# Negated maxima copied into the score banks by ScalarE, exponentials of 1,024 columns, projections in half columns

**Profile.** How to read it: one execution, slowest core, us unless ns; L and a number is a source line. 1 busy time by engine, 2 the same in 40 slices (tenths; PEclk the granted TensorE clock), 3 DMA queues, 4 the chain that set the end, 5 groups by cost and what they waited for, 6 DMA issues and landing times.

```text
span 1744.6 us, 24597 instructions
## 1 busy us (share of the span) xinstructions
PE 1650.6 (95%) x8281; PEld 778.2 (45%) x8281; DVE 1082.2 (62%) x1530; ACT 801.8 (46%) x1613; POOL 1296.8 (74%) x1088
## 2 busy tenths in 40 slices
PE   6977757999999999999999999999999999999997
PEld 6964413444444444444444444444444444444444
DVE  8018845666666666666666666666666666676631
ACT  2323312555555555555555555444444545554452
POOL 1007268688889898988899887787888888977764
PEclk9988878999999999999999999999999999999999
DMA  3004532111111111111111121111111111000002
GB/s 118 0 2 142 172 121 72 45 40 40 40 46 40 40 40 46 40 40 40 46 55 55 55 74 59 51 35 60 62 60 51 58 53 48 6 1 1 13 16 64
DMA packets 64121, 89.31 MB, mean 51 GB/s; under 512 B 5312, under 2 KB 45312, under 8 KB 63488
## 3 DMA queue, kind: packets, MB, share of 16 engines
q1 hardware_dynamic: 64000, 87.79, 16.1%
HBM read 67.32 MB, written 20.45 MB: 50 GB/s over the span
## 4 chain that ended last, share of the span: by engine, by line
PE 85%; DVE 1%; DMA 0%; issue 0%; ACT 0%; SPq 0%; ACTq 0%; DVEq 0%
PE av L1037 27%; PE s_ps L1025 25%; PE mx_ps L989 10%; PE s_ps L1018 7%; PE s_ps L973 7%; PE s_ps L1087 2%; PE s_ps L1045 2%; DVE tops L878 1%; PE s_ps L1051 1%; PE s_ps L997 1%; PE mx_ps L1087 1%; PE s_ps L1075 1%; PE s_ps L1058 1%; PE mx_ps L973 0%; DMA xc<-x2t_dram 0%
## 5 line engine op out<-in xcount | busy, mean ns | idle before, releaser
L878 DVE TENSOR_REDUCE tops<-mx_ps 128x2 f32<-128x1024 f32 x512 | 625.4, 1221 | 399.5 <-PE mx_ps L989 399.3
L1163 ACT ACTIVATE probs<-s_ps 128x512 f32<-128x512 f32 x1024 | 555.7, 595 | 393.4 <-PE s_ps L1025 392.3
L849 POOL TENSOR_TENSOR sum_hi<-sum_hi,probs 128x512 f32<-128x512 f32 x448 | 571.1, 1275 | 152.2 <-ACT probs L1163 141.0
L1025 PE MATMUL s_ps<-q_s,k_s 64*128 64x512 f32 x2048 | 535.1, 590 | 0.0
L1037 PE MATMUL av<-probs,v_sb 128*64 128x512 f32 x2048 | 495.7, 605 | 0.0
L989 PE MATMUL mx_ps<-k_hi,q_hi 64*128 64x512 f32 x1024 | 342.1, 641 | 19.8 <-DVE tops L878 19.8
L903 DVE TENSOR_TENSOR sum_ps<-probs,sum_ps 128x512 f32<-128x512 f32 x448 | 309.5, 691 | 25.5 <-ACT probs L1163 2.3
L1018 PE MATMUL s_ps<-shift_t,pick 64*128 64x512 f32 x1024 | 307.9, 569 | 0.0
L1037 PEld LDWEIGHTS av<-probs,v_sb 128*64 128x64 f32 x2048 | 124.3, 136 | 292.0 <-ACT probs L1163 215.5
L1025 PEld LDWEIGHTS s_ps<-q_s,k_s 64*128 64x128 f32 x2048 | 206.4, 186 | 75.7 <-issue 42.6
L793 POOL TENSOR_TENSOR mixed_v<-xv_c,gates 128x640 f32<-128x640 f32 x128 | 158.4, 1258 | 65.8 <-DMA xv_c<-xv_dram 64.7
(11 more groups left out here) (117 smaller groups left out, 1199.4 us busy)
## 6 DMA issues: line engine op xcount, KB each, us to landing
xc<-x2t_dram SPq DMA_DIRECT2D x60, 512.0 KB, 4.1
xv_c<-xv_dram SPq DMA_DIRECT2D x64, 320.0 KB, 4.3
xv_dram<-tok_sb SPq DMA_DIRECT2D x32, 160.0 KB, 1.8
x_sb<-x SPq DMA_DIRECT2D x4, 1024.0 KB, 7.3
x_dram<-x_sb SPq DMA_DIRECT2D x8, 512.0 KB, 5.3
x2t_dram<-xn_t SPq DMA_DIRECT2D x8, 512.0 KB, 3.8
x<-x_dram SPq DMA_DIRECT2D x32, 128.0 KB, 3.8
out<-y SPq DMA_DIRECT2D x64, 64.0 KB, 2.0
```

Of the source, the lines that this page charges most:

```text
L849: e.tensor_tensor(a, a0, x, ALU.add).then_inc(hi_added, 1)
L878: v.tensor_reduce(tops[:, u % 2, i, c, :], mx_ps[:], AX.X, ALU.max).then_inc(mx_free, 1)
L1025: mm(s_ps[2 * pair_of(g) + h][:], k_s[p % 2][HALVES[h], j * P:(j + 1) * P], q_s[u % SLOTS][HALVES[h], :], start=False, stop=True).then_inc ...
L1163: a(probs[g % PBUF][:, h, :], s_ps[2 * pair_of(g) + h][:], ACT.Exp, scale=SCALE).then_inc(exp_done, 1)
```

**Timings so far.**

- median of 3 runs: 1744.54 us (1743.78 to 1746.1)
- profiled execution: 1746.39 us
- span in its profile: 1744.6 us
- busy: TensorE: 1650.6 us, 95%
- busy: VectorE: 1082.2 us, 62%
- busy: ScalarE: 801.8 us, 46%
- busy: GpSimd: 1296.8 us, 74%
- TensorE's granted clock, mean: 0.980
- `shifts` (L1018), share of the chain that ended last: 7%
- `scores` (L1025) and `product` (L1037), the same: 25% and 27%

**Computes.**

```python
q = (x @ Wq).reshape(b, t, 8, 64)            # 8 heads of 64
k = (x @ Wk).reshape(b, t, 8, 64)
wv = topk_mask(x @ Ws, 2) * sigmoid(x @ Ws)  # 5 experts, 2 chosen, for each head
v = einsum('bthe,btek->bhtk', wv, einsum('btd,edk->btek', x, Wv))
probs = softmax(einsum('bhid,bhjd->bhij', q * 64 ** -0.5, k), axis=-1)
attn = einsum('bhij,bhjd->bihd', probs, v)
out = einsum('bthe,bthk,ekd->btd', topk_mask(x @ Wd, 2), attn, Wo)
return x + out
```

**Change tried.** For all steps but the first block's two, and the second step of a block that follows one with small tasks, the matmul with `pick` is dropped. ScalarE writes the negated maxima into the step's two banks with one copy of 1,024 columns from SBUF (`seed`), issued behind the exponentials of the block before. The scores of such a step wait for that copy and are added to it. The two exponentials of a step become one of 1,024 columns. The maxima are spread over all partitions by eight matmuls with an identity (`spread_shift`) instead of four transposes, and take both banks of a pair. Projections are written in two halves of 64 output columns of the weights. The last addition of a unit on VectorE writes `sum_lo` itself, and ScalarE's copy of it is gone. Some of the output rows' tasks move to other blocks.

```diff
+def seeded(g):
+    n, second = divmod(g, BLOCK)
+    return n > 0 and not (second and BESIDE[g - 1 - BLOCK])
...
                     for k in range(DC):
-                        ins = mm(bank_of(key), w_pair[p % 2][:, k, 0 if what == "k" else 1, :], tokens[:, k, :],
-                                 start=(k == 0), stop=(k == DC - 1))
+                        for half in HALVES:
+                            ins = mm(bank_of(key)[half, :], w_pair[p % 2][:, k, 0 if what == "k" else 1, half],
+                                     tokens[:, k, :], start=(k == 0), stop=(k == DC - 1))
...
-                def turn_shift(u):
-                    bank = shift_bank(u)
+                def spread_shift(u, h):
                     pe.wait_ge(shift_ready, u + 1)
                     for i in range(4):
-                        ins = nc.tensor.transpose(bank[:, i * P:(i + 1) * P],
-                                                  shift[:, u % 2, i].rearrange("p h d -> p (h d)"), ident[:])
-                    ins.then_inc(shift_turned, 1)
+                        ins = mm(shift_banks(u)[:, h, i * P:(i + 1) * P], shift[:, u % 2, i, h:h + 1].to_broadcast([P, P]),
+                                 ident_r[:], start=True, stop=True)
+                    if h:
+                        ins.then_inc(shift_turned, 1)
...
                 def scores(g):
                     u, j = divmod(g, UNIT)
                     p = u // NCH
+                    if seeded(g):
+                        pe.wait_ge(seed_in, seeds(g))
...
                     for step in (g, g + 1):
-                        shifts(step)
+                        if not seeded(step):
+                            shifts(step)
                         scores(step)
...
-                def exponential(g, h):
-                    act.wait_ge(s_full, 2 * g + h + 1)
+                def exponential(g):
+                    act.wait_ge(s_full, 2 * g + 2)
...
-                    a(probs[g % PBUF][:, h, :], s_ps[2 * pair_of(g) + h][:], ACT.Exp, scale=SCALE).then_inc(exp_done, 1)
+                    a(probs[g % PBUF][:], s_pair[pair_of(g)][:], ACT.Exp, scale=SCALE).then_inc(exp_done, 2)
+
+                def seed(g):
+                    act.wait_ge(exp_done, 2 * g - 4 if g % BLOCK else 2 * g)
+                    act.wait_ge(shift_in, g // UNIT + 1)
+                    a(s_pair[pair_of(g)][:], shift_t[g // UNIT % 2][:].bitcast(F32), ACT.Copy).then_inc(seed_in, 1)
...
-                def sums_over(u):
-                    act.wait_ge(lo_added, (UNIT - 1) * (u + 1))
-                    if u:
-                        act.wait_ge(summed_up, u)
-                    a(sum_lo[:], sum_ps[:], ACT.Copy).then_inc(lo_out, 1)
...
                     for step in range(g, min(g + BLOCK, STEPS)):
-                        for h in range(2):
-                            exponential(step, h)
-                sums_over(NU - 1)
+                        exponential(step)
+                    for step in (g + BLOCK, g + BLOCK + 1):
+                        if step < STEPS and seeded(step):
+                            seed(step)
```

More of the change, by code:

```diff
@@ L488 @@
 BLOCK = 2
+CONSTS = 7
 LEAD = 20
@@ L516, in turned_in @@
     u, j = divmod(g, UNIT)
-    if UNIT + 1 <= u < UNIT + 9 and j in (8, 12):
-        return 2 * (u - UNIT - 1) + (j == 12)
+    if UNIT + 1 <= u < UNIT + 9 and j in (8, 10):
+        return 2 * (u - UNIT - 1) + (j == 10)
     if u in (NU - 2, NU - 1) and j in (0, 6, 10):
@@ L524, in projected_in @@
 def projected_in(g):
-    return turned_in(g - BLOCK) if g >= BLOCK else None
+    for lag in (BLOCK, 2 * BLOCK):
+        if g >= lag and turned_in(g - lag) is not None and ((g - lag) % UNIT == 10) == (lag == 2 * BLOCK):
+            return turned_in(g - lag)
+    return None
 PROJECTIONS = {}
@@ L544 @@
         _what.append(("sums", _u - 1))
+    if projected_in(_g) is not None:
+        _what.append(("projected", projected_in(_g)))
     if _u and _j == 4:
@@ L547 @@
     if _j == 12 and _u < NU - 1:
-        _what.append(("shift", _u + 1))
+        _what += [("shift", _u + 1)] * 2
     if turned_in(_g) is not None:
         _what.append(("turned", turned_in(_g)))
-    if projected_in(_g) is not None:
-        _what.append(("projected", projected_in(_g)))
     BESIDE[_g] = _what
@@ L559, in pair_of, with seeds @@
     return (n + second) % 2
+def seeded(g):
+    n, second = divmod(g, BLOCK)
+    return n > 0 and not (second and BESIDE[g - 1 - BLOCK])
+def seeds(g):
+    return sum(seeded(x) for x in range(g + 1))
 def summed(g):
@@ L589, in attend @@
         tops = sb("tops", [P, 2, 4, NCH, 2])
-        shift = sb("shift", [P, 2, 4, 2, DH])
-        shift_t = [sb(f"shift_t{n}", [P, CH], F32R) for n in range(2)]
+        shift = sb("shift", [P, 2, 4, 2], F32R)
+        ident_r = sb("ident_r", [P, P], F32R)
+        shift_t = [sb(f"shift_t{n}", [P, 2, CH], F32R) for n in range(2)]
         sum_lo = sb("sum_lo", [P, CH])
@@ L608, in attend @@
         wo_sb = sb("wo_sb", [P, 3, D])
-        s_ps = [psum(f"s_ps{n}", [P, CH]) for n in range(4)]
+        s_pair = [psum(f"s_ps{n}", [P, 2, CH]) for n in range(2)]
+        s_ps = [s_pair[n // 2][:, n % 2, :] for n in range(4)]
         mx_ps = psum("mx_ps", [P, 2, CH])
@@ L617, in attend @@
         mx_full, mx_free = sem("mx_full"), sem("mx_free")
-        shift_ready, shift_turned, shift_in = sem("shift_ready"), sem("shift_turned"), sem("shift_in")
+        shift_ready, shift_turned, shift_in, seed_in = sem("shift_ready"), sem("shift_turned"), sem("shift_in"), sem("seed_in")
         s_full, exp_done, av_step, o_out = sem("s_full"), sem("exp_done"), sem("av_step"), sem("o_out")
-        lo_added, hi_added, lo_out = sem("lo_added"), sem("hi_added"), sem("lo_out")
+        lo_added, hi_added = sem("lo_added"), sem("hi_added")
         summed_up, sums_kept, sums_turned = sem("summed_up"), sem("sums_kept"), sem("sums_turned")
@@ L623, in attend @@
         o_turned, o_ready = sem("o_turned"), sem("o_ready")
+        ident_copied = sem("ident_copied")
         xv_in, v_link, v_ready = [sem(f"xv_in{n}") for n in range(3)], sem("v_link"), sem("v_ready")
@@ L628, in attend @@
         x1_in, out_in = [sem(f"x1_in{n}") for n in range(2)], [sem(f"out_in{n}") for n in range(2)]
-        FIRST_BANK = {("k", 0, 0): mx_ps[:, 0, :], ("q", 0, 0): mx_ps[:, 1, :], ("k", 0, 1): s_ps[0][:],
-                      ("k", 0, 2): s_ps[1][:], ("k", 0, 3): s_ps[2][:], ("q", 0, 1): s_ps[3][:], ("q", 0, 2): av[:]}
+        FIRST_BANK = {("k", 0, 0): mx_ps[:, 0, :], ("q", 0, 0): mx_ps[:, 1, :], ("k", 0, 1): s_ps[0],
+                      ("k", 0, 2): s_ps[1], ("k", 0, 3): s_ps[2], ("q", 0, 1): s_ps[3], ("q", 0, 2): av[:]}
         def beside(what, of):
@@ L638, in bank_of, with shift_banks @@
         def bank_of(key):
-            return FIRST_BANK[key] if key in FIRST else beside("projection", PROJECTIONS[key])[:]
-        def shift_bank(u):
-            return beside("shift", u) if u else sum_ps
+            return FIRST_BANK[key] if key in FIRST else beside("projection", PROJECTIONS[key])
+        def shift_banks(u):
+            return s_pair[next(pair_of(g) for g in BESIDE if ("shift", u) in BESIDE[g])] if u else mx_ps
         def sums_bank(u):
@@ L773, in _ @@
                 pool.wait_ge(consts, 4)
-                e.memset(shift[:], 0.0).then_inc(consts, 1)
-                pool.wait_ge(consts, 5)
+                for n, x in enumerate((wo_sb, acc_t[0], acc_t[1])):
+                    pool.wait_ge(consts, CONSTS - 3 + n)
+                    e.memset(x[DH:P, 2, :], 0.0).then_inc(consts, 1)
+                pool.wait_ge(consts, CONSTS)
                 v_links, o_links = [0], [0]
@@ L881, in maximum @@
                             eng.wait_ge(shift_turned, u - 1)
-                        elif u == 0:
-                            eng.wait_ge(consts, 5)
                         eng.wait_ge(mx_free, m + 1)
-                        v.tensor_reduce(shift[:, u % 2, :, :, 0], tops[:, u % 2].rearrange("p i c h -> p i h c"), AX.X, ALU.max,
+                        v.tensor_reduce(shift[:, u % 2], tops[:, u % 2].rearrange("p i c h -> p i h c"), AX.X, ALU.max,
                                         negate=True).then_inc(shift_ready, 1)
@@ L894, in add_low @@
                     if j == 1:
-                        if u:
-                            eng.wait_ge(lo_out, u)
+                        if g == 1:
+                            eng.wait_ge(shift_in, 1)
                         else:
-                            eng.wait_ge(shift_in, 1)
+                            eng.wait_ge(lo_added, summed(g) - 1)
                         former = probs[(g - 1) % PBUF][:, 0, :]
@@ L902, in add_low @@
                         former = sum_ps[:]
-                    v.tensor_tensor(sum_ps[:], x, former, ALU.add).then_inc(lo_added, 1)
+                    to = sum_ps
+                    if j == UNIT - 1:
+                        if u:
+                            eng.wait_ge(summed_up, u)
```

(53 more changed lines are left out.)

**Predicted.** The prediction took TensorE to bound the kernel in the attention. Its terms, 75 freed - 18 spread maxima + 7 halved projections - 11 waits = 53 us, gave 1691 us, range 1666 to 1716.

**Effect.** The kernel now needs 3.2% less time.

The changed kernel takes 1688.53 us (median, 1687.83 to 1691.56), the kernel before 1744.7 us beside it: a ratio of 0.9678 (0.9664 to 0.9693), 56 us less. The profiled execution took 1687.83 us.

What follows compares the result with a forecast made beforehand.

Steps and rivals of the forecast that it cites:

- The price of a dropped pair: Matmuls with pick on TensorE: each pair costs 0.23 us a step; about 327 of 512 steps lose it, freeing 75 us.
- blocks without small tasks: Blocks of 4.71 us, 4.25 needed on TensorE, would take about 4.4 through ScalarE: gain 0.3 us, not 0.46; 10 us off.
- ragged waits: Allowance for uneven waits, place not named: 1 us taken off the gain.
- blocks with small tasks leave room for the copies: Blocks with small tasks were said to have room for ScalarE's copies; no loss of their own was set.
- the loop: ScalarE, blocks without small tasks: 1.05 us wait, two exponentials 2.17, copy about 1.08, then next scores; about 4.4 us with semaphores.
- Spreading the maxima: TensorE: eight matmuls where four transposes took 0.58 us; gives back 0.6 us in 31 units, 18 us.
- Projections in halves: TensorE: same form as the product ahead, so one refill of the array goes, some 5 to 10 us saved.
- The bad outcome that the forecast named: ScalarE copies cost 1.5 us, two-copy blocks loop about 5.2, GpSimd sums delay exponentials: about 1765 us; slower had chance 0.05.

**Why the prediction was right, and which of its terms were off.**

The forecast was 1691 us, between 1666 and 1716, and faster with a chance of 0.92. The kernel took 1688.53 us against 1744.7 us.

**The main cause.** TensorE bounds the attention, and ScalarE's copies take a pair of matmuls off it in 327 of 512 steps. With these copies taken out of the changed kernel, the matmuls back and all else of the change left in, it took 1745.3 us, the time of the kernel before (ratio 0.9997): all of the 56 us come from this exchange, and what else was changed adds up to nothing. The chain was read right: a pair of matmuls with pick, which the page lists with 569 ns each, costs TensorE only 0.23 us from start to start, and ScalarE was idle for half of the time.

**The price of a dropped pair.** 327 times 0.23 us were taken as 75 us freed. The attention runs in units of 16 steps, two steps to a block, and a block's period is the time from its first scores to those of the next. Blocks in which one pair is dropped and nothing waits for ScalarE give just 0.23 us: against the kernel with the copies taken out, the periods of the blocks at steps 4 and 6 fell by 0.22 and 0.24 us. In all about 57 us arrived (1745.3 - 1688.5).

**The waits were undersized.** The forecast took off 11 us, 10 of them for blocks without small tasks and 1 for ragged waits; it was 75 - 57 = 18 us. Two kinds make it up, and the starts in the changed kernel's trace, summed over units 1 to 29, give 12.0 and 5.5 us for them.
- The step that missed is the sentence that blocks with small tasks leave room for the copies, with 1 us for the rest. The projection at the end of a block is copied out of its bank by ScalarE in two copies, and the second step of the next block needs that bank. Since the first step no longer starts with 0.23 us of matmuls with pick, TensorE comes to the bank sooner and waits: first to second scores 1.25 us, 1.09 before. With one of the two copies left out it was 1.09 us again and the kernel took 1682.9 us. These waits come to 9.2 us. Behind the copy of the spread maxima the second scores come 0.09 us late in the same way, 2.8 us in all; this part is read from the trace, and no run took it away.
- In blocks where both pairs are dropped some 0.1 us is lost, 5.5 us in all, where the forecast set 10. Neither the place nor the loop was the one named. The loss is there in blocks with small tasks too (steps 0 and 12). And at step 10, where 4.4 us was forecast and 4.35 measured, the forecast had scores, two steps' exponentials and one copy in turn set the block: splitting the exponentials put off that chain by 0.06 us and left the 4.35 us. The 0.09 us come from the second copy: it ends just as the second scores are due, so their weights are loaded late. With that copy halved the product started 2.05 us after the first scores and not 2.13, and the block at step 12 went from 5.36 to 5.29 us. At step 10 VectorE's two reductions and two additions then took over and held the block at 4.35 us.

**How a late load shows.** In unit 0 of the changed kernel, where both copies are done early, the weights of the second scores are loaded at 290.91, 0.43 us ahead of their matmul and under the one that runs, and the product starts 2.04 us after the first scores. The Trainium skill, "TensorE: Matmul & The Clock Gate", section "Step-by-step: what each phase is for", says that TensorE draws weight loads ahead of matmuls in flight. The trace agrees where the copy is done in time: with the halved copy the load came at 895.90 for scores at about 896.32. Behind the late copy it came at 898.40, for scores at 898.42. The second scores start 0.86 us after the first in all three; the 0.09 us show only from there to the product, and the traces don't say why there.

**The other terms.** Spreading the maxima was set at 18 us and took 0.44 us in each of 31 units, 14 us. Projections in halves were set at a gain of 5 to 10 us and gave 12: with full columns the kernel took 1700.7 us. Only the refill ahead of a projection had been counted, but the way back to the maxima became shorter too (1.91 us to 1.81). These two nearly cancel. Two exponentials of 1,024 columns in a row take 1.97 us, 0.98 each, and so do two copies, where the forecast had 1.08 each; that is a part of why ScalarE's loop had room. The bad outcome that the forecast named needed copies of 1.5 us.

**GpSimd.** At 95% busy it was the closest candidate for the bad outcome, but in the changed kernel's trace ScalarE's exponentials stand idle for it only 7 times, 3.3 us in all.

**The sum.** It comes to 75 - 14 + 12 - 18 = 55 us, and some 2 us more by the output rows' tasks, whose changes the forecast left out: with the copies taken out, a unit that has them took 47.5 us against 47.8 before. 56 were measured. The forecast had 53: its terms were off by 4, 5, 7 and 2 us, and they partly cancelled. So the cause and the direction were right by reasoning, and that the time came within 3 us was in part luck.

**What to carry to other kernels.**

Price a matmul that is to go by the distance between starts, and then look at what it was covering: taking 0.23 us from the head of a block turned a bank release with slack into a wait of 0.16. A copy on another engine that replaces a matmul should be done well before its reader is due: here nothing was lost with the reader's weights loaded 0.4 us ahead of it, and 0.09 us with them loaded 0.02 ahead. When several loops come within 0.1 us of each other, shortening one of them can show nothing in the period; the starts inside the block show which loop holds.

**What was not expected of the hardware.**

- The same matmuls cost 0.09 us more when their weight load waits for a semaphore until they are due (scores to product 1.28 us and not 1.19). The halved copy took that away, and in unit 0, where the copies are done early, it isn't there.
- With projections in the form of the products (128 rows by 64 columns) about 0.1 us is saved at either end: product to projection 1.77 us and not 1.87, projection to maxima 1.81 and not 1.91.
- Four exponentials of 512 columns took 2.17 us where the second scores come 1.09 us after the first (the kernel before), and 2.07 where they come 0.87 us after them (exponentials split again, step 10); two of 1,024 took 1.97.
